# Eight-core macaron block: one routed stage's last slices run one by one, weights in other places of their buffer, and some weight loads issued at other points

## The edit

- R1's slices 6 and 7 run one after the other, as the slices before them, where they were mixed (6 and 7 on strips 2 and 3, then 6 and 7 on strips 0 and 1). R2 keeps the mixed order.
- Pieces of `wt`: the middle stage (S1B, S2A) moves from 0 to 3 to 2 to 5, wq from 4, 5 to 0, 1, wu stays in 6, 7. R2's slices lie in 0, 1, 6, 7 and 4, 5, 2, 3 in turn, and S2B's in 0, 6 and 1, 7.
- Loads: wq is issued when R1's slice 6 is through its first product, where it was issued at the first tile of S1B; wu four tiles into S1B, where it was two. The middle stage's first slice follows the second product of R1's slice 6, its second slice the first product of R1's slice 7.
- R2's first load (w1 of slice 0, 2 MB) goes out 16 attention steps later, at step 4 of block 15. The loads of slice 1 of R1 and of R2 (4 MB) also wait until strip 3 has been transposed.

What is computed stays as it was.

```diff
@@ -27,7 +27,10 @@
 FIRST = []
 for _part in range(6):
     FIRST.append(len(TILES))
-    if _part in (R1, R2):
+    if _part == R1:
+        TILES += [(R1, 0, _i) for _i in (0, 1, 2, 3, 4)]
+        TILES += [(R1, _sl, _i) for _sl in range(1, 8) for _i in (4, 2, 3, 0, 1)]
+    elif _part == R2:
         TILES += [(_part, 0, _i) for _i in (0, 1, 2, 3, 4)]
         TILES += [(_part, _sl, _i) for _sl in range(1, 6) for _i in (4, 2, 3, 0, 1)]
         TILES += [(_part, _sl, _i) for _sl in (6, 7) for _i in (4, 2, 3)]
@@ -190,41 +193,32 @@
         seen[piece] += 1
         FILL[key] = (piece, 16 * seen[piece])
 
-    def shared(part, half):
+    def shared(part, places):
         for sl in range(8):
-            put((part, sl, 1, 0), 4 * half + 2 * (sl % 2))
-            put((part, sl, 2, 0), 4 * half + 2 * (sl % 2) + 1)
-
-    def routed(part, first):
+            put((part, sl, 1, 0), places[sl % 2][0])
+            put((part, sl, 2, 0), places[sl % 2][1])
+
+    def routed(part, places):
         for sl in range(8):
-            half = (first + sl) % 2
             for which in (1, 2):
                 for e in range(2):
-                    put((part, sl, which, e), 4 * half + 2 * (which - 1) + e)
-
-    shared(S1A, 1)
+                    put((part, sl, which, e), places[sl % 2][which - 1] + e)
+
+    shared(S1A, ((4, 5), (6, 7)))
     seen[4] -= 1
     for sl in (2, 4, 6):
         FILL[(S1A, sl, 1, 0)] = (4, FILL[(S1A, sl, 1, 0)][1] - 16)
-    routed(R1, 0)
+    routed(R1, ((0, 2), (4, 6)))
     for l in range(16):
-        put(("mid", l, 1), 2 * (MID[l] % 2))
-        put(("mid", l, 2), 2 * (MID[l] % 2) + 1)
+        put(("mid", l, 1), 2 + 2 * (MID[l] % 2))
+        put(("mid", l, 2), 3 + 2 * (MID[l] % 2))
     for q in range(4):
-        put(("att", q), 4 + q)
-    routed(R2, 1)
-    shared(S2B, 1)
+        put(("att", q), (0, 1, 6, 7)[q])
+    routed(R2, ((0, 6), (4, 2)))
+    shared(S2B, ((0, 6), (1, 7)))
 
 
 fill_all()
-
-
-def half_of(part, sl):
-    if part in (S1A, S2B):
-        return 1
-    if part in (S1B, S2A):
-        return 0
-    return (sl + (1 if part == R2 else 0)) % 2
 
 
 def filled(k, which, e):
...
@@ -734,7 +728,7 @@
                 t.wait_ge(s_lt[b % 2], 16 * (b // 2 + 1))
             for kc in range(8):
                 ins = t.matmul(pms[:, :], lnt(b)[:, 128 * kc:128 * kc + 128],
-                               piece(4 + kc // 4, (kc % 4) * 2048 + dh * 1024, 1024),
+                               piece(kc // 4, (kc % 4) * 2048 + dh * 1024, 1024),
                                start=(kc == 0), stop=(kc == 7))
                 if kc == 7:
                     ins.then_inc(s_mf, 1)
@@ -1340,10 +1334,14 @@
                     if k == FINAL[(part, sl - 2)]:
                         gp_routed(g, part, sl, 1)
             if k == FINAL[(R1, 6)]:
-                gp_mid(g, 0, 1)
-                gp_mid(g, 0, 2)
+                for q in range(2):
+                    gp_wa(g, q)
+            if k == FINAL[(R1, 7)]:
+                gp_mid(g, 1, 1)
+                gp_mid(g, 1, 2)
             if k == FINAL[(R2, 6)]:
-                gp_shared(g, S2B, 0)
+                for sl in range(2):
+                    gp_w(g, S2B, sl, 1, 0)
 
         def gp_second_half(g, k):
 
@@ -1360,10 +1358,11 @@
                     if k == FINAL[(part, sl - 2)]:
                         gp_routed(g, part, sl, 2)
             if k == FINAL[(R1, 6)]:
-                gp_mid(g, 1, 1)
-                gp_mid(g, 1, 2)
+                gp_mid(g, 0, 1)
+                gp_mid(g, 0, 2)
             if k == FINAL[(R2, 6)]:
-                gp_shared(g, S2B, 1)
+                for sl in range(2):
+                    gp_w(g, S2B, sl, 2, 0)
 
         def gp_loads(g, k, u):
             ends = list(FINAL.values()) + list(MIDLAST.values())
@@ -1378,14 +1377,12 @@
                 if q in (0, 1) and u == 6:
 
                     g.wait_ge(s_mm2, m2(FIRST[part] - 1))
+                    g.wait_ge(s_t[3], strip_fill(part, 3))
                     gp_routed(g, part, 1, 1 + q)
 
         def gp_early(g, k):
-            if k == FIRST[S1B]:
-                g.wait_ge(s_mm2, m2(k - 1))
-                for q in range(2):
-                    gp_wa(g, q)
-            if k == FIRST[S1B] + 2:
+            if k == FIRST[S1B] + 4:
+                g.wait_ge(s_mm2, m2(FIRST[S1B] - 1))
                 for q in range(2, 4):
                     gp_wa(g, q)
 
@@ -1430,7 +1427,7 @@
                     g.tensor_tensor(eg[:, :], eg[:, :], bp[:, :], ALU.add).then_inc(s_gb, 1)
                 if hs == 22 and inside(b - 1):
                     gp_scatter(g, 1, b - 1)
-                if hs == 20 and b == 14:
+                if hs == 4 and b == 15:
                     g.wait_ge(s_mf, MISC[("q", 15, 1)] + 1)
                     gp_routed(g, R2, 0, 1)
                 if s == NS + 14:
```

More of the change, by code:

```diff
@@ L530, in pe_mm1 @@
             routed = part in (R1, R2)
+            pc0 = filled(k, 1, 0)[0]
             if u == 0:
@@ L551, in pe_mm1 @@
             out = mm1_bank(k, hc)[:, 0:wd]
-            half = half_of(part, sl)
             for kc in range(4 * (u % 2), 4 * (u % 2) + 4):
@@ L557, in pe_mm1 @@
                         lhs = wt[:, bass.ds(pe_reg[2 * i + q]
-                                            + (half * 32768 + hc * 2048 + kc * 256),
+                                            + (pc0 * 8192 + hc * 2048 + kc * 256),
                                             256)].bitcast(BF16)
@@ L569, in pe_mm1 @@
                 else:
-                    lhs = piece(4 * half + 2 * (sl % 2), hc * 2048 + kc * 256, 256)
+                    lhs = piece(pc0, hc * 2048 + kc * 256, 256)
                     rhs = strip(2 + i, kc)
@@ L579, in pe_mm2 @@
             routed = part in (R1, R2)
-            half = half_of(part, sl)
+            pc0 = filled(kk, 2, 0)[0]
             got = mm2_tile(kk, u)
@@ L602, in pe_mm2 @@
                 if routed:
-                    rhs = wt[:, bass.ds(pe_reg[2 * i + tb // 2] + (half * 32768 + 16384 + hc * 2048 + dh * 1024),
+                    rhs = wt[:, bass.ds(pe_reg[2 * i + tb // 2] + (pc0 * 8192 + hc * 2048 + dh * 1024),
                                         1024)].bitcast(BF16)
                 else:
-                    rhs = piece(4 * half + 2 * (sl % 2) + 1, hc * 2048 + dh * 1024, 1024)
+                    rhs = piece(pc0, hc * 2048 + dh * 1024, 1024)
                 ins = t.matmul(out, h_ap(kk, hc, tb * 128, 128), rhs,
@@ L641, in pe_dead @@
         def pe_dead(t, sl):
-            half = half_of(R1, sl)
+            pc0 = FILL[(R1, sl, 2, 0)][0]
             for e in range(2):
@@ L652, in pe_dead @@
                     ins = t.matmul(pav[32 * i:32 * i + 1, :], rb1[:, col:col + 1],
-                                   piece(4 * half + 2 + e, hc * 2048 + dh * 1024, 1024),
+                                   piece(pc0 + e, hc * 2048 + dh * 1024, 1024),
                                    start=(sl == 0 and hc == 0), stop=(sl == 7 and hc == 3),
```

## What the kernel has to compute

```python
def ffn(x):      # two routed experts of hidden size 4096, and a shared one
    top1 = argmax(softmax(xf @ gate_w.T))
    masked = xf[None] * one_hot(top1).T[:, :, None]
    h = relu(einsum('end,edh->enh', masked, w1) + b1)
    routing = (einsum('enh,ehd->end', h, w2) + b2).sum(0)
    return routing + relu(xf @ sw1 + sb1) @ sw2 + sb2
def attn(x):     # q = k = v, 16 heads of the flat reshape
    q = einsum('bse,oe->bso', x, wq) + bq;  qh = q.reshape(16, b, s, 64)
    p = softmax(einsum('hbqd,hbkd->hbqk', qh, qh) / 32)
    return einsum('bse,oe->bso', (p @ qh).reshape(b, s, 1024), wu) + bu
x = x + 0.5 * ffn(layernorm(x))
x = x + attn(layernorm(x))
x = x + 0.5 * ffn(layernorm(x))
```

## Where the time went without the edit

| | us |
|---|---|
| time before, median of 3 (lowest to highest) | 2517.21 (2503.04 to 2519.01) |
| the profiled execution's own time | 2500.12 |
| span of its slowest core, core 4 | 2498.5 |
| spans of the other seven cores | 2443.9 to 2459.8 |
| median span of die 0, of die 1 | 2449.1, 2449.5 |

### One profiled run, no edit

The page is one execution under the profiler, slowest core; times in us unless marked ns, Lnnn a source line. Parts: engine busy times, 40 slices in busy tenths (PEclk is TensorE's granted clock), DMA queues, the critical chain, the costliest instruction groups (busy, mean ns, idle before and its releaser), DMA issues.

```text
span 2498.5 us, 48437 instructions; the slowest of 8 cores (2443.9 to 2498.5 us)
## 1 busy us (share of the span) xinstructions
PE 2324.6 (93%) x13683; PEld 1185.2 (47%) x13948; DVE 1237.6 (50%) x2051; ACT 961.4 (38%) x1865; POOL 266.0 (11%) x267
## 2 busy tenths in 40 slices
PE   5999999999999699999999999799589999999998
PEld 2444666666664233333333333235356666664443
DVE  5665333333344356656665566446133333334764
ACT  3221222222222277777777777551122222222211
POOL 1211000000001111111111111000000000001520
PEclk9999999999999899999999999999799999999999
DMA  9896844444498634534534445528943333377862
GB/s 197 172 192 99 185 69 69 69 69 69 69 212 188 115 81 93 120 93 112 109 83 134 107 97 102 89 56 153 100 77 69 69 69 69 69 214 209 212 134 85
DMA packets 150038, 285.79 MB, mean 114 GB/s; under 512 B 100528, under 2 KB 100528, under 8 KB 133040
## 3 DMA queue, kind: packets, MB, share of 16 engines
q0 software_dynamic: 26768, 164.12, 37.3%
q1 hardware_dynamic: 123040, 118.56, 18.8%
HBM read 331.40 MB, written 61.87 MB: 157 GB/s over the span
## 4 chain that ended last, share of the span: by engine, by line
PE 79%; DVE 7%; DMA 5%; issue 5%; SPq 2%; POOL 1%; ACT 1%; DVEq 0%; ACTq 0%; POOLq 0%
PE sc L607 27%; PE pm L564 17%; PE pm L572 14%; PE pm L607 6%; PE pav L696 4%; PE sc L680 4%; DMA ac<-ac 2%; PE pms L721 2%; PE pms L736 2%; DMA eg<-ac 2%; PE pm L561 1%; DVE ac L970 1%; DMA ac<-x 1%; SPq L1581 1%; DVE tt L1084 1%
## 5 line engine op out<-in xcount | busy, mean ns | idle before, releaser
L970 DVE SCALAR_TENSOR_TENSOR ac<-sc,ac 128x512 f32<-128x512 f32 x780 | 536.5, 691 | 722.1 <-PE sc L607 719.1
L607 PE MATMUL sc<-wt,hh 128*128 (+1 forms) x3244 | 854.8, 381 | 24.7 <-issue 14.2
L1249 ACT ACTIVATE ac<-sc,sml 128x1024 bf16<-128x1024 f32 x512 | 565.8, 1109 | 206.7 <-PE sc L682 206.6
L564 PE MATMUL pm<-tt,wt 128*128 128x256 bf16 x4096 | 526.6, 273 | 33.4 <-issue 22.5
L572 PE MATMUL pm<-tt,wt 128*128 128x512 bf16 x1961 | 519.3, 383 | 15.4 <-DVE hh L976 6.4
L564 PEld LDWEIGHTS pm<-tt,wt 128*128 x4096 | 399.0, 98 | 188.8 <-issue 50.1
L1274 ACT ACTIVATE hh<-pm,eg 128x256 bf16<-128x256 f32 x512 | 214.5, 470 | 678.9 <-PE pm L564 674.9
L607 PEld LDWEIGHTS sc<-wt,hh 128*128 128x128 bf16 x3392 | 330.2, 98 | 303.0 <-issue 34.4
L572 PEld LDWEIGHTS pm<-tt,wt 128*128 128x128 bf16 x2048 | 185.9, 98 | 258.8 <-issue 67.1
L1280 ACT ACTIVATE hh<-pm,b1t 128x512 bf16<-128x512 f32 x152 | 104.4, 687 | 455.3 <-PE pm L572 455.3
L607 PE MATMUL pm<-wt,hh 128*128 128x512 bf16 x824 | 212.8, 380 | 8.7 <-DVE ac L970 6.1
(11 more groups left out here) (118 smaller groups left out, 1136.8 us busy)
## 6 DMA issues: line engine op xcount, KB each, us to landing
wt<-w POOLq DMA_DIRECT2D x127, 1024.0 KB, 12.2
ys<-ac SPq DMA_DIRECT2D x34, 512.0 KB, 5.7
xs<-ac SPq DMA_DIRECT2D x24, 512.0 KB, 5.0
tt<-xs SPq DMA_DIRECT2D x24, 512.0 KB, 5.0
ac<-x SPq DMA_DIRECT2D x16, 512.0 KB, 9.1
xs<-tt SPq DMA_DIRECT2D x16, 512.0 KB, 2.7
ac<-xs SPq DMA_DIRECT2D x16, 512.0 KB, 5.7
lnx<-ac SPq DMA_DIRECT2D x24, 256.0 KB, 2.5
```

The lines of the kernel that those rows point to most:

```text
L564: ins = t.matmul(out[:, 256 * q:256 * q + 256], lhs, strip(i, kc)[:, 256 * q:256 * q + 256], start=(kc == 0 and q == 0), stop=(kc == 7 and ...
L607: ins = t.matmul(out, h_ap(kk, hc, tb * 128, 128), rhs, start=(hc == 0), stop=(hc == 3))
L970: v.scalar_tensor_tensor(out=dst, in0=ps, scalar=0.5, in1=dst, op0=ALU.mult, op1=ALU.add).then_inc(s_ev, 1)
L1249: s_.activation(p_ap(g), (sc0, sc1)[g % 2][:, :], AF.Exp, bias=sml[:, 22 + b % 2:23 + b % 2], scale=SCALE, accum_out=zst[:, z:z + 1]).then ...
```

## A guess before measuring

TensorE was taken to bound the kernel nearly everywhere (93% busy on the slowest core). From the median of 2517 us, gains of 13, 12 and 19 us, with 6 for the clock, gave 2467 us, between 2430 and 2508.

## Timing with the edit

New time over old: 0.969, so faster.

The changed kernel takes 2439.86 us (median of 4 runs, 2429.77 to 2687.58), the kernel before 2513.24 us (4 runs, 2503.04 to 2519.01). The ratio is 0.969, with a 95% interval of 0.9643 to 0.9737. The profiled execution took 2440.83 us.

What follows compares the result with a forecast made beforehand.

Steps and rivals of the forecast that it cites:

- Attention's first q: Where attention begins, q waits 15.1 to 15.3 us for transposed rows beside wu's 2 MB; 10 to 15 us back, 13 summed.
- the 6 us that the forecast added for the clock: The clock falls after each stop; fewer stops are worth a few microseconds more, 6 in the sum.
- Block 15's scores: Near attention's last blocks, scores wait for transposed q beside R2's first 2 MB, now later; 5 to 15 us, 12 summed.
- The stop at R2's start on one unlucky core: At R2's start core 4 alone stops 37.8 us; holding slice 1's 4 MB wins half, 19 us, as copies stay.
- The way to the other side: Third stall not from slice 1's loads, held slice 1 waits: 40 us lost against 25 won, about 2532; slower 0.07.
- the early load of wq: Where attention begins, wq is there early in the new order; counted within the first gain of 10 to 15 us.
- the crowding of R1's last transfers: Before attention, R1's last stores, reloads and second middle slice are pushed into fewer tiles; no separate size given.

## Looking back

### Why the prediction was right, and where its sizes were off

The change made the kernel 3.1% faster (2439.86 us against 2513.24), because three groups of weight loads no longer run beside DMA transposes that TensorE waits for: with the three new issue times alone in the kernel before, it took 2428.95 us. The prediction had named these three places and 2467 us, 27 us more than measured. "Typical core" below is the median of the eight cores' spans in a run.

1. Attention's first q: 13 us were forecast, from wu's 2 MB going out beside the transpose of the normalised rows. With wu's load alone put back into the changed kernel, q waited 14 to 16 us again and the typical core rose from between 2421 and 2424 us to between 2437 and 2439 us, about 16 us. Right: the 6 us that the forecast added for the clock were not measured apart and are in the 16, 12 and 38 us measured here.
2. Block 15's scores: 12 us were forecast, from R2's first 2 MB beside the transpose of q. With this load alone put back the typical core rose to between 2432 and 2435 us, about 12 us, and the transpose took 23.0 to 35.5 us to land where it takes 3.0. Right.
3. The stop at R2's start on one unlucky core: 19 us were forecast, half of the 37.8 us seen on the slowest core, since copies to memory beside the transposes stay where they are. This term was mis-sized: the copies by themselves did little harm. With the hold (slice 1's 4 MB wait until strip 3 is transposed) alone taken out of the changed kernel, the time rose from between 2427.71 and 2440.83 us to between 2453.65 and 2488.35, in the medians from 2434 to 2473, 38 us; with the hold alone added to the kernel before, the slowest core stood 6 to 7 us above the typical one, not 18 to 57. Most of the stop belonged to slice 1's 4 MB. The 37.8 us themselves came from an execution of 2500.12 us, while the sum starts from 2517. This term explains most of the 27 us (38 against 19); 4 us more are the kernel before, which took 2513.24 over four runs and not 2517.21. The three as measured add up to 66 us of the 73 by which the medians differ. The prediction also has core 4 stopping alone; core 2 of that execution stood 7.1 us as well.
4. The way to the other side, that slice 1 would wait for its held weights, did not come: no core of the changed kernel shows TensorE waiting for them.
5. The forecast counted the early load of wq towards the first gain, and the crowding of R1's last transfers in the new order against it. Neither shows: with the new order, the new places and the early wq kept and the three issue times put back, the kernel took 2508.41 us (ratio to the kernel before 1.0043, 0.9977 to 1.0108); with only the three issue times in the kernel before it took 2428.95 us.

Why only some cores stopped at R2's start can be read in part from the profiles. In three profiled runs without the hold (the kernel before, the changed one with the hold taken out, and the changed one with all three issue times put back), 24 cores in all, take the time from the issue of strip 3's transpose to that of slice 1's loads, and TensorE's idle time before matmuls of the first products from 1690 to 1860 us, for transfers or with no cause that the profile names:

| loads issued after the transpose by | cores | idle time of TensorE, us |
|---|---|---|
| under 3 us | 3 | 43.5 to 57.4 |
| 3 to 5 us | 12 | 0.8 to 38.6, six of them over 4 |
| over 5 us | 9 | at most 0.8 |
| with the hold, five profiled runs: 9.8 to 14.2 us | 40 | at most 10.2 |

So the stop looks like a race between two queues. SyncE issues the strip after its other transfers are out, GpSimd issues the weights by TensorE's progress; a core that is a few microseconds behind in the first loses up to 57 us, and the slowest of eight cores sets the time. That is how the kernel before had a typical core of 2449 us and a time of 2513. The distance does not decide alone: between 3 and 5 us, 3.47 us went with 0.8 us of idle time and 3.76 us with 38.6. Nor does the hold end the race. The next transpose, that of the small fifth tile (`eg`), is then issued within 1.4 us of the held loads, and the three cores of the 40 on which it came earliest (0.66 to 0.81 us before the loads) are the three with the most idle time: 6.0, 9.9 and 10.2 us, where no other has over 3.9. No run moved that transpose.

### What to carry to other kernels

Before a bulk load is issued, look for a transpose in flight at that moment that an engine will wait for, and hold the load until the transpose's semaphore has come, if its slack allows: one added wait was worth nearly 40 us here. Where only the slowest of several cores stops, compare the same two issue times on a core that stops and on one that doesn't. When a change joins a regrouping of buffers with new issue times, time each alone; here three small lines did everything.

### What the runs showed of the hardware

A DMA transpose suffers badly from bulk loads beside it: the transpose of q took 3.0 us without them and 23.0 to 35.5 us beside 2 MB of weights. At R2's start, with the hold taken out, the clash was worse than bandwidth sharing: the DMA engines were busy and moved some 20 GB/s on a core that stopped, while a core of the same run that did not stop moved mostly 150 to 250 GB/s in the same stretch. Such a crawl does not need strip 3's transpose in flight. Core 7 of the changed kernel had one after that transpose had landed, for 17 us behind the issue of the held loads and of the next transpose (columns as in the stretches above, the last one GB/s):

```profile
1730.00:1747.00 17.00, 13.53 (x93) 8.80 (x91) 5.64 (x9) 3.35 (x8) 0.00 (x0) 1.00 0.61 21
```

The Trainium skill says, on the page "DMA: Bandwidth & Descriptors", section "Queues, rings and completion order", that each DMA engine takes turns between the queues with work, a packet at a time. That transpose and loads both slowed down (four pieces of weights took 88.2 us to land on the core that stopped, 22.5 us on the one that did not) agrees with such sharing; the fall to 20 GB/s is not explained by it, and no run here shows what does.

In or right after these crawls TensorE also stood still where the program has no wait: 37.57 us between two matmuls of one group in the changed kernel with its three issue times put back, 20.0 us in the kernel before and 9.4 us in the changed one. The Trainium skill says, on the page "Runtime: NRT & Kernel Launch", section "Instruction fetch mechanics", that an engine's sequencer fetches its next instructions through a DMA queue of its own. The traces bear out that a late fetch makes these stops. The page of the changed kernel has a queue marked `instruction` with 150 packets of 16 KB (2.46 MB); TensorE has some 38,500 records in the trace. In the eight traces 11 stops of this kind are longer than 4 us, on 11 cores; in each of them exactly one such packet lands, TensorE goes on 1.2 to 1.5 us after it, and none had landed in the 17 to 23 us before the stop. On the core with the 37.57 us one packet came in the 60 us from 1740; on a core of the same run that did not stop, five (queue, packets, MB, share):

```profile
q8 instruction: 1, 0.02, 0.1%
```

```profile
q8 instruction: 5, 0.08, 0.5%
```

So a crawl costs TensorE twice, through the late transpose and through its late instructions, and the 9.4 us left on one core of the changed kernel are of the second kind. No run changed the fetch, so this rests on the times alone, and what causes the crawls stays open.
